# A subtraction of the weighted messages moves from GpSimd to VectorE

**Profiler page.** The page is one execution under the profiler, slowest core; times in us unless marked ns, Lnnn a source line. Parts: engine busy times, 40 slices in busy tenths (PEclk is TensorE's granted clock), DMA queues, the critical chain, the costliest instruction groups (busy, mean ns, idle before and its releaser), DMA issues.

```text
span 2176.1 us, 55140 instructions
## 1 busy us (share of the span) xinstructions
PE 2006.2 (92%) x21584; PEld 1322.6 (61%) x21584; DVE 1625.6 (75%) x3549; ACT 1063.2 (49%) x1963; POOL 637.3 (29%) x574
## 2 busy tenths in 40 slices
PE   5978999999899999999899999999899999999998
PEld 4776566574656557474656657475665747465663
DVE  5265968687686968788696867778696877869685
ACT  2346354454545445364545446464545545454552
POOL 2003223240423224051322415142332405132340
PEclk7898999999999999999999999999999999999999
DMA  7431103030212103030210303031120303121021
GB/s 247 124 93 60 49 31 98 20 118 20 90 40 67 61 21 119 20 108 21 83 57 19 110 20 115 16 97 40 56 74 20 118 20 100 30 79 59 11 79 39
DMA packets 110802, 144.30 MB, mean 66 GB/s; under 512 B 9657, under 2 KB 75577, under 8 KB 110522
## 3 DMA queue, kind: packets, MB, share of 16 engines
q1 hardware_dynamic: 107019, 137.72, 20.0%
q10 hardware_dynamic: 3504, 2.79, 0.5%
HBM read 118.78 MB, written 21.70 MB: 65 GB/s over the span
## 4 chain that ended last, share of the span: by engine, by line
issue 58%; POOL 23%; PE 10%; DVE 5%; DMA 1%; ACT 1%; POOLq 1%; SPq 0%; DVEq 0%; ACTq 0%
POOL a_lo L1065 14%; POOL m_lo L1058 3%; POOL spectrum L1051 3%; POOL a_hi L1071 2%; PE ps L1904 2%; PE ps L1843 2%; POOL rstd L1041 1%; PE ps L674 1%; PE ps L1830 1%; PE ps L719 1%; DMA w_raw<-in_weights 1%; PE ps L749 1%; DVE spectrum L1424 1%; PE ps L1752 0%; PE ps L775 0%
## 5 line engine op out<-in xcount | busy, mean ns | idle before, releaser
L1065 POOL TENSOR_TENSOR a_lo<-E,a_hi 128x512 f16<-128x512 f32 x256 | 353.1, 1389 | 312.4 <-ACT a_hi L1146 311.3
L1843 PE MATMUL ps<-spectrum,wf_hi 128*128 128x65 f16 x7936 | 398.4, 193 | 0.0
L1843 PEld LDWEIGHTS ps<-spectrum,wf_hi 128*128 128x128 f16 x7936 | 381.0, 97 | 17.0
L1843 PE MATMUL ps<-spectrum,wf_lo 128*128 128x65 f16 x3968 | 384.2, 193 | 0.0
L1843 PEld LDWEIGHTS ps<-spectrum,wf_lo 128*128 128x128 f16 x3968 | 361.0, 97 | 28.4
L1410 DVE SCALAR_TENSOR_TENSOR E<-E,adj 128x512 f32<-128x512 f32 x256 | 216.9, 852 | 88.1 <-DMA adj<-in_adj_t 52.0
L1904 PE MATMUL ps<-xc,w_hi 128*128 128x512 f16 x768 | 212.9, 379 | 25.1 <-DVE xc L1563 25.1
L1137 ACT ACTIVATE E<-ps,nsq 128x512 f32<-128x512 f32 x256 | 173.6, 684 | 116.5 <-PE ps L1815 112.6
L1146 ACT ACTIVATE a_hi<-E 128x512 f16<-128x512 f32 x256 | 160.7, 628 | 118.3 <-DVE E L1410 118.0
L1071 POOL TENSOR_TENSOR a_hi<-h_hi,a_lo 128x512 f32<-128x512 f16 x64 | 73.9, 1165 | 492.8 <-ACT a_lo L1207 492.8
L1830 PE MATMUL ps<-a_hi,m_hi 128*128 128x512 f16 x512 | 194.0, 379 | 5.0 <-DVE xc L1421 5.0
(11 more groups left out here) (221 smaller groups left out, 4506.4 us busy)
## 6 DMA issues: line engine op xcount, KB each, us to landing
adj<-in_adj_t SPq DMA_DIRECT2D x256, 256.0 KB, 2.8
xrow<-in_x SPq DMA_DIRECT2D x16, 896.0 KB
tr<-in_x SPq DMA_DIRECT2D x32, 256.0 KB, 2.8
out<-c2f SPq DMA_DIRECT2D x32, 256.0 KB, 2.5
out<-tr SPq DMA_DIRECT2D x32, 256.0 KB, 2.9
w_raw<-in_weights SPq DMA_DIRECT2D x34, 128.0 KB, 3.6
turned_taps_d<-turned_taps SPq DMA_DIRECT2D x17, 256.0 KB, 3.7
tap_units<-turned_taps_d SPq DMA_DIRECT2D x9, 476.0 KB
```

What stands on the lines that cost most here:

```text
L1065: nc.gpsimd.tensor_tensor(a_lo[:, j % T], E[:, j % E_RING], a_hi[:, j % T], ALU.subtract).then_inc(pool_alo, 1)
L1843: ins = nc.tensor.matmul(dst, wt[:, w, m * P:(m + 1) * P], data[:, v, 0:WINDOWS], start=(n == 0), stop=(n == count - 1))
```

**Timings so far.**

- median of 3 runs: 2173.73 us (2172.14 to 2174.96)
- profiled execution, own time: 2177.85 us
- its span: 2176.1 us
- TensorE matmul busy: 2006.2 us (92%)
- VectorE busy: 1625.6 us (75%)
- ScalarE busy: 1063.2 us (49%)
- GpSimd busy: 637.3 us (29%), of it 353.1 in the subtraction that the change moves

**Task.**

```python
s = x @ w_se.T + b_se
sq = jnp.sum(s * s, axis=-1)
dist = sq[:, :, None] + sq[:, None, :] - 2.0 * jnp.einsum('bnd,bmd->bnm', s, s)
A = jnp.exp(-dist) * mask
msg = jax.nn.relu(x @ w_msg.T + b_msg)
x_nmp = jnp.einsum('bnm,bmd->bnd', A, msg)      # the product that uses the weights
...                                              # beside it: a 17-tap convolution over the nodes
x_in = jnp.concatenate([x_conv, x_nmp], axis=-1)
...                                              # a gated recurrent unit on x_in and x
```

**Patch.** GpSimd no longer subtracts. VectorE does, with the same operands and shape, in its own program order: piece j is subtracted right after piece j+2 has been weighed, and the last three right after the last weighing. The semaphore that TensorE and ScalarE wait on is now VectorE's.

```diff
@@ GpSimd
                 minus(b)
-                for j in range(PIECES):
-                    pool.wait_ge(act_ahi, PIECES * b + j + 1)
-                    nc.gpsimd.tensor_tensor(a_lo[:, j % T], E[:, j % E_RING], a_hi[:, j % T], ALU.subtract).then_inc(pool_alo, 1)
                 if not last:
                     norm(b + 1)
@@ ScalarE, exponential(j)
-                    wait(act, pool_alo, PIECES * b + j + 1 - E_RING)
+                    wait(act, a_low, PIECES * b + j + 1 - E_RING)
@@ VectorE
+                def low(j):
+                    dve.wait_ge(act_ahi, PIECES * b + j + 1)
+                    nc.vector.tensor_tensor(a_lo[:, j % T], E[:, j % E_RING], a_hi[:, j % T], ALU.subtract).then_inc(a_low, 1)
...
                 weigh(2)
+                low(0)
                 unit(0)
                 weigh(3)
+                low(1)
                 weigh(4)
+                low(2)
                 unit(1)
                 weigh(5)
+                low(3)
...
                 weigh(7)
+                low(5)
                 weigh(8)
+                low(6)
...
                 weigh(15)
+                low(13)
+                low(14)
+                low(15)
                 turned(6)
                 turned(7)
                 ends()
@@ TensorE, passing(j)
-                    pe.wait_ge(pool_alo, PIECES * b + j + 1)
+                    pe.wait_ge(a_low, PIECES * b + j + 1)
```

More of the change, by code:

```diff
@@ L929, in build @@
         pool_mlo = sem("pool_mlo")
-        pool_alo = sem("pool_alo")
+        a_low = sem("a_low_done")
         pool_d = sem("pool_d")
@@ L1172, in nmp @@
                         if h == 0 and d == 1:
-                            act.wait_ge(pool_alo, PIECES * (b + 1))
+                            act.wait_ge(a_low, PIECES * (b + 1))
                         nc.scalar.activation(by_rest(n_hi[d], h), ps[:, BANK_NMP[h][d], :].rearrange("p (r n) -> p r n", r=2), ACT.Copy,
@@ L1588, in body @@
                 weigh(6)
+                low(4)
                 unit(2)
                 weigh(7)
+                low(5)
                 weigh(8)
+                low(6)
                 unit(3)
@@ L1595, in body @@
                 weigh(9)
+                low(7)
                 quarter()
@@ L1598, in body @@
                 weigh(10)
+                low(8)
                 eighth()
@@ L1601, in body @@
                 weigh(11)
+                low(9)
                 eighths()
                 weigh(12)
+                low(10)
                 unit(5)
@@ L1607, in body @@
                 weigh(13)
+                low(11)
                 turned(3)
@@ L1610, in body @@
                 weigh(14)
+                low(12)
                 unit(6)
```

**Outcome.** The edit hardly moved the run time (+0.38%).

The changed kernel takes 2182.23 us (median of 18 runs, 2175.84 to 2194.48) against 2174.68 us before (18 runs, 2170.42 to 2180.40): a ratio of 1.0038, 95% interval 1.0024 to 1.0053, some 8 us slower. The profiled execution took 2185.45 us, its span is 2183.6 us.

A forecast was written before the change was run, and what follows sets the result against it. VectorE was taken to bound the kernel up to the convolution's handover. Added 9.8 us a batch, 8.6 after hiding, less 7.7 of removed stretching, leaves 0.9; times 16 is 14 us, so 2188 us, between 2164 and 2206.

The forecast's parts named there:

- VectorE sets the end: From about 1090 us to the convolution's handover VectorE is busy without a gap; TensorE waits there, 25.1 us in 16 waits.
- the added work: On VectorE, 16 subtractions a batch, starting 0.60 to 0.62 us apart, add 9.8 us a batch.
- the removed stretching: VectorE operations behind the DMA wait no longer stretch under GpSimd's subtractions: eight full hits of 0.96 us, 7.7 a batch.
- two subtractions: Those of pieces 0 and 1 hide before VectorE's adjacency DMA wait, leaving 8.6 of 9.8 us a batch.
- The sum: Over a batch, added work less hidden part and removed stretching leaves 0.9 us; 16 batches give 14 us.
- The strongest way to the other side: On VectorE, 12 hits save 11.5 us a batch; handover returns at most 1.6: 2149 us. Faster by over 0.2%: chance 0.2.
- The late release: E's buffers are freed later, so a waiting exponential may delay a weighing: tenths of a microsecond, nothing added, range leaned slower.

**Why it became slower, and where the prediction stood.**

**The main cause.** A subtraction costs VectorE more when VectorE does it than when GpSimd does it beside VectorE. The kernel with no subtraction on either engine gives both prices: VectorE is busy 1507.7 us in it, 1625.6 before the change and 1661.1 after. So each of GpSimd's 256 subtractions had lengthened VectorE's other operations by 0.46 us on average, and each of VectorE's own takes 0.60. The change adds the difference, 35.5 us; 19.6 of them fell into time in which VectorE had waited, and by the rest, some 16 us in 16 batches, the stage grew that runs from the first weighing of a batch to the end of the convolution's result (a weighing is VectorE's product of one of the 16 pieces with the adjacency matrix). In time, the kernel without subtractions took 2130.3 us: GpSimd's subtraction had cost 42 us (2172.4 against 2130.3), VectorE's costs 50 (the same 42 and the 8 of the change). Both reach the end by one door: the gate products on TensorE use the convolution's result, and their weight loads wait for VectorE, 1.2 us in all without the subtraction, 42.8 us before the change and 54.9 after it.

**Where VectorE's price is paid.** Up to weighing 12 VectorE often waits, for the adjacency piece, for the exponential and for TensorE's products (10.1 us a batch without subtractions), and there ten subtractions of 0.60 us lengthen the way by only 0.96 us (28.61 us against 27.65). Behind weighing 12 it waits for 1.3 us, and six subtractions, 3.6 us, lengthen the stretch to the end of the convolution's result by 2.7: it takes 33.05 us without subtractions, 34.99 with GpSimd stretching VectorE, 35.71 with VectorE subtracting. The last three subtractions stand in a row behind the last weighing and are paid in full: the part behind that weighing takes 26.53 us before the change, as without any subtraction, and 28.33 after it, and leaving these three out took 33 us off the changed kernel.

**The prediction's terms.** It said that VectorE sets the end from the middle of the pieces to the handover to the gate products. That was right: three subtractions less a batch, 1.8 us of VectorE's time, took 33 us off the 16 batches. It put the added work at 9.8 us a batch; 153.4 us in 16 batches are 9.6. It put the removed stretching at eight full hits of 0.96 us, 7.7 a batch; 117.9 us are 7.4, spread over many hits of different size (a weighing was longer by 0.16 us on average). It hid two subtractions, 1.2 us a batch, in VectorE's waits; the idle time in the stage fell by 19.6 us, 1.2 a batch. The sum gave 0.9 us a batch, and the stage grew by 0.99. So the mechanism and all three sizes held.

One thing in it was luck, and one was missing. The 1.2 us did not hide where the prediction put them: the wait for the adjacency piece fell from 52.0 to 41.1 us, but the waits before weighings as a whole stayed (88.1 and 87.6 us). What went was the waiting for TensorE's products in the middle of the pieces, 13.7 and 9.0 us in two groups of additions, now 1.0 and 2.8: 18.9 us, 1.2 a batch. Missing was the rest of the batch. The prediction took the stage for the whole: the stage's 15.8 us in 16 batches, against its 14, became some 8 in the time because the rest of the batch grew shorter, for which it had no term.

The Trainium skill, page "SBUF — State Buffer", section "Who interferes with whom", states that a VectorE instruction with two SBUF inputs contends with a GpSimd instruction that reads SBUF, by an exclusive lock, and that one with at most one SBUF input, outside the two-port modes, does not. The trace agrees: with GpSimd's subtractions beside it and without, the addition with two SBUF inputs took 1158 and 697 ns, the one that reads PSUM 420 and 423 ns.

**The strongest way to the other side** was more hits than eight, with the gain limited to TensorE's matmul wait at the handover, 1.6 us a batch. The limit was wrong, though the 1.6 us were read rightly from the matmuls: the weight load in front of a matmul waits for the same result and had 32.9 us, and for an earlier result of VectorE's, from the messages, the weight loads waited another 9.9. Leaving the subtraction out gained 42.1 us where 25 was the stated bound.

**The late release** of E's buffers, for which tenths of a microsecond were expected and nothing added, does hold one exponential and with it a weighing, by 0.81 us in the batch looked at; over the whole span the waits of weighings for an exponential grew from 36.1 to 40.4 us. With one subtraction moved ahead, so that the wait fell to 0.32 us, the kernel took 2181.1 us against 2172.7 before the change, a ratio of 1.0034 beside 1.0038. The early pieces as a whole are worth little: with pieces 0 to 6 back on GpSimd the ratio was 1.0028 (1.0016 to 1.0040), which overlaps the changed kernel's interval.

**What stays open.** The stage from the first weighing to the end of the convolution's result grew by 0.99 us a batch in the profiled execution, 15.8 us in all, and the span by 7.5. The other 8.3 us came back in the rest of the batch, which took 61.24 us on average before and 60.69 after. TensorE's granted clock stood at 1.2 GHz for 58 us of the loop before and 41 after, always in the window transforms at the head of a batch. The same matmuls take 0.82 us at 1.2 GHz and 0.49 at 2.4, so these 17 us are worth about 7, an estimate from the two traces. It is not the profiled execution alone: the mean granted clock was 0.9714 in 36 executions before (0.968 to 0.978) and 0.9743 in 18 after (0.969 to 0.981). Why the clock is higher with the change, no run shows, and the prices of 42 and 50 us hold some microseconds of the same kind (38 us at 1.2 GHz without subtractions). The attempt to take the adjacency wait away, by issuing four loads ahead of the stores, only moved the wait (35.9 us in 14 waits), so its share by itself was not shown. Leaving only the last three pieces to GpSimd, the part in which its subtraction cost nothing, was not tried.

**What to carry to other kernels.**

When work moves from GpSimd to VectorE, set two prices against each other: the operation's own time on VectorE, and the stretching of the two-SBUF-input operations that it removes; a run without the work at all gives both. Here they were 0.60 and 0.46 us of VectorE's time for each subtraction, 50 and 42 us of the kernel's, so the move could hardly pay. Then place the moved work where another engine paces VectorE, and not behind the last such point. Read the waits of TensorE from the weight loads as well as from the matmuls: here the loads' rows had 42.8 us where the row read from the matmuls had 25.1, and taking the wait away gained 42.1.

**What the hardware showed.**

GpSimd's subtraction of 128x512 takes at least 1.15 us, VectorE's 0.68 (0.60 from start to start), and each full hit of the first cost VectorE 0.96 us. So a subtraction on the idle GpSimd costs VectorE more than doing it itself when it fully meets an operation with two SBUF inputs (0.96 against 0.60 us), and hardly anything when it meets one that reads PSUM (420 against 423 ns on average). Over all of them it cost 0.46. GpSimd pays too: before the change the 14 of its 256 subtractions that met no such VectorE operation took 1.15 to 1.16 us, the longest of the others 1.74.

Splitting the pieces between the engines can be worse than either: with 0 to 6 on VectorE and 7 to 15 on GpSimd the kernel took 2196.6 us, against 2182.2 with all on VectorE and 2172.4 with all on GpSimd. The other split, 0 to 6 on GpSimd, took 2178.8.

TensorE's clock fell within the window transforms after TensorE had idled twice, 2.8 us and then 2.7. Kernel before, its timeline (start, us, matmuls of the transform, idle before):

```profile
1055.43 1.15 PE L1787 MATMUL ps<-fmat,work 128*128 128x256 f16 x9 [2.82 <-issue]
...
1058.17 0.49 PE L1787 MATMUL ps<-fmat,work 128*128 128x256 f16 x3
...
1061.48 0.82 PE L1787 MATMUL ps<-fmat,work 128*128 128x256 f16 x3 [2.73 <-DVE spectrum L1389]
```

Three matmuls that take 0.49 us at 2.4 GHz take 0.82 at 1.2 GHz; the granted clock stood at the lower level for 3.4 us in this batch.
